# New call lists for four engines, and an out-projection by plain fp32 matmuls

## The diff under test

Three things. (1) The out-projection takes yg and the scaled W_out as they are: four plain fp32 matmuls of 256 columns for each chunk; WO, y_hi and y_lo with the calls that made them are gone, and sq gets tiles of its own. (2) The lists of TensorE, ScalarE, VectorE and GpSimd stand in another order. (3) PSUM_FILLS is dealt anew to fit. Diff, cut to its core (PSUM_FILLS and the middle of the lists are left out):

```diff
-Y_SPLIT_BY_DVE = ((1, 1),)
...
-        WO = [sb(f"wo_{part}", n_wo, F32R) for part in ("hi", "lo")]
...
-        wo2 = [w[:, :].rearrange("p (k n) -> p k n", k=NQ) for w in WO]
...
-        sq = [stage_io[:, n_wi + c * DI:n_wi + (c + 1) * DI] for c in range(TPS)]
+        sq = [sb(f"sq{c}", DI)[:, :] for c in range(TPS)]
...
-        y2 = [[sb(f"y{c}_{part}", DI, F32R) for part in ("hi", "lo")] for c in range(TPS)]
...
-        def act_wo_hi(a):
-            a.wait_ge(wo_scaled, 1)
-            for n in range(2):
-                cols = slice(n * n_wo // 2, (n + 1) * n_wo // 2)
-                ins = a.activation(WO[0][:, cols], st_wo[:, cols], ACT.Copy)
-            ins.then_inc(wo_split[0], 1)
-
-        def pool_wo_lo(g):
-            g.wait_ge(wo_split[0], 1)
-            g.tensor_tensor(WO[1][:, :], st_wo, WO[0][:, :].bitcast(F32), ALU.subtract).then_inc(wo_split[1], 1)
 
...
-        def act_y_hi(a, s, c):
-            a.wait_ge(mx["yg"], s * TPS + c + 1)
-            a.activation(y2[c][0][:, :], yg[c][:, :], ACT.Copy).then_inc(mx["yhi"], 1)
-
         def act_square(a, s, c):
             a.wait_ge(mx["yg"], s * TPS + c + 1)
-            if s == 0:
-                a.wait_ge(wo_split[1], 1)
+            if s:
+                a.wait_ge(mx["ssq"], (s - 1) * TPS + c + 1)
             a.activation(sq[c], yg[c][:, :], ACT.Square).then_inc(mx["sq"], 1)
-
-        def y_lo(eng, s, c):
-            eng.wait_ge(mx["yhi"], s * TPS + c + 1)
-            eng.tensor_tensor(y2[c][1][:, :], yg[c][:, :], y2[c][0][:, :].bitcast(F32),
-                              ALU.subtract).then_inc(mx["ylo_dve" if (s, c) in Y_SPLIT_BY_DVE else "ylo"], 1)
-
-        def y_split(eng, s, c):
-
-            by_dve = len([m for m in Y_SPLIT_BY_DVE if m <= (s, c)])
-            if (s, c) in Y_SPLIT_BY_DVE:
-                eng.wait_ge(mx["ylo_dve"], by_dve)
-            else:
-                eng.wait_ge(mx["ylo"], s * TPS + c + 1 - by_dve)
 
...
-            pe.wait_ge(wo_split[1], 1)
-            y_split(pe, s, c)
-            product(pe, dst[:, 0:D], lambda a, k: y2[c][a][:, k * P:(k + 1) * P], lambda a, k: wo2[a][:, k, :],
-                    range(NQ)).then_inc(done, 1)
+            pe.wait_ge(wo_scaled, 1)
+            pe.wait_ge(mx["yg"], s * TPS + c + 1)
+            for q in range(NQ):
+                ins = pe.matmul(dst[:, 0:D], yg[c][:, q * P:(q + 1) * P], st_wo[:, q * D:(q + 1) * D],
+                                start=(q == 0), stop=(q == NQ - 1))
+            ins.then_inc(done, 1)
...
-            for n in range(19):
+            for n in range(0, 17):
                 pe_warm(pe, n)
             pe_turn(pe, 0)
-            for n in range(19, 23):
+            for n in range(17, 23):
                 pe_warm(pe, n)
             pe_first(pe, 0, 0)
             pe_first(pe, 0, 1)
+            pe_first(pe, 0, 2)
+            pe_turn(pe, 1)
             pe_first(pe, 0, 3)
-            pe_turn(pe, 1)
-            pe_first(pe, 0, 2)
+            pe_first(pe, 1, 0)
+            pe_first(pe, 1, 1)
+            pe_second(pe, 0, 0, 0)
             pe_second(pe, 0, 1, 0)
-            pe_first(pe, 1, 0)
+            pe_second(pe, 0, 0, 1)
             pe_second(pe, 0, 1, 1)
-            pe_second(pe, 0, 0, 0)
-            pe_second(pe, 0, 0, 1)
-            pe_first(pe, 1, 1)
             pe_second(pe, 0, 1, 2)
             pe_second(pe, 0, 0, 2)
             pe_second(pe, 0, 0, 3)
             pe_second(pe, 0, 1, 3)
+            pe_first(pe, 1, 2)
+            pe_second(pe, 1, 0, 0)
+            pe_second(pe, 1, 1, 0)
+            pe_turn(pe, 2)
             pe_first(pe, 1, 3)
-            pe_second(pe, 1, 0, 0)
-            pe_first(pe, 1, 2)
-            pe_turn(pe, 2)
-            pe_second(pe, 1, 1, 0)
+            pe_bcdt(pe, 0)
+            pe_pair(pe, 0, 'X', 0)
...
+            pe_out(pe, 0, 0)
+            pe_ms(pe, 0, 0)
+            pe_out(pe, 0, 1)
+            pe_ms(pe, 0, 1)
+            pe_pair(pe, 1, 'G', 0)
+            pe_px(pe, 1, 0)
             pe_bc(pe, 1)
-            pe_ms(pe, 0, 0)
-            pe_out(pe, 0, 0)
-            pe_ms(pe, 0, 1)
+            pe_px(pe, 1, 1)
             pe_sums(pe, 1)
             pe_decay(pe, 1, 0, 1)
-            pe_out(pe, 0, 1)
-            pe_decay(pe, 1, 0, 0)
-            pe_px(pe, 1, 0)
-            pe_cpt(pe, 1)
-            pe_decay(pe, 1, 1, 1)
-            pe_px(pe, 1, 1)
-            pe_state(pe, 1)
             pe_decay(pe, 1, 1, 0)
             pe_turn(pe, 4)
-            pe_y(pe, 1, 0)
+            pe_decay(pe, 1, 1, 1)
+            pe_decay(pe, 1, 0, 0)
+            pe_state(pe, 1)
             pe_first(pe, 2, 1)
             pe_first(pe, 2, 0)
+            pe_cpt(pe, 1)
+            pe_first(pe, 2, 2)
+            pe_y(pe, 1, 0)
+            pe_first(pe, 2, 3)
             pe_y(pe, 1, 1)
-            pe_first(pe, 2, 3)
-            pe_first(pe, 2, 2)
+            pe_out(pe, 1, 0)
+            pe_out(pe, 1, 1)
             pe_ms(pe, 1, 0)
-            pe_out(pe, 1, 0)
+            pe_second(pe, 2, 1, 0)
             pe_ms(pe, 1, 1)
-            pe_out(pe, 1, 1)
-            for n in range(3):
-                pe_second(pe, 2, 0, n)
-            pe_second(pe, 2, 1, 0)
+            pe_second(pe, 2, 0, 2)
+            pe_second(pe, 2, 0, 0)
             pe_second(pe, 2, 1, 2)
+            pe_second(pe, 2, 0, 1)
+            pe_second(pe, 2, 1, 3)
+            pe_turn(pe, 5)
             pe_second(pe, 2, 1, 1)
-            pe_turn(pe, 5)
-            pe_second(pe, 2, 1, 3)
             pe_second(pe, 2, 0, 3)
-            for n in range(3):
-                pe_first(pe, 3, n)
+            pe_first(pe, 3, 0)
+            pe_first(pe, 3, 1)
+            pe_first(pe, 3, 2)
+            pe_second(pe, 3, 0, 0)
+            pe_first(pe, 3, 3)
+            pe_second(pe, 3, 0, 1)
             pe_second(pe, 3, 1, 0)
-            pe_first(pe, 3, 3)
-            pe_second(pe, 3, 0, 0)
             pe_second(pe, 3, 1, 1)
+            pe_second(pe, 3, 0, 2)
             pe_second(pe, 3, 1, 2)
-            pe_second(pe, 3, 0, 2)
-            pe_second(pe, 3, 0, 1)
             pe_second(pe, 3, 0, 3)
             pe_second(pe, 3, 1, 3)
...
+            act_wa_hi(a, 0)
+            act_xt_hi(a, 0)
+            act_wa_hi(a, 1)
             act_warm(a)
-            act_wa_hi(a, 0)
-            act_wa_hi(a, 1)
-            act_xt_hi(a, 0)
             act_wa_hi(a, 2)
+            act_hidden(a, 0, 0)
             act_wa_hi(a, 3)
-            act_hidden(a, 0, 0)
             act_hidden_hi(a, 0, 0)
+            act_hidden(a, 0, 1)
+            act_wb_hi(a, 0)
+            act_xt_hi(a, 1)
+            act_hidden_hi(a, 0, 1)
+            act_wb_hi(a, 1)
             act_bias_hi(a)
-            act_wb_hi(a, 0)
-            act_hidden(a, 0, 1)
-            act_wb_hi(a, 1)
-            act_hidden_hi(a, 0, 1)
-            act_xt_hi(a, 1)
+            act_hidden(a, 0, 2)
             act_wb_hi(a, 2)
-            act_hidden(a, 0, 2)
+            act_hidden(a, 0, 3)
...
             dve_veps(v, 0)
             dve_normed(v, 0)
             dve_wa_lo(v, 0)
+            dve_xt_lo(v, 0)
             dve_stats(v, 1, 0)
-            dve_xt_lo(v, 0)
+            dve_stats(v, 1, 1)
             dve_wa_lo(v, 1)
+            dve_moments(v, 1)
+            dve_clip(v)
+            dve_veps(v, 1)
             dve_wa_lo(v, 2)
-            dve_stats(v, 1, 1)
             dve_wa_lo(v, 3)
-            dve_moments(v, 1)
-            dve_veps(v, 1)
+            dve_normed(v, 1)
+            hidden_lo(v, 0, 0)
+            wb_lo(v, 0)
+            dve_xt_lo(v, 1)
+            hidden_lo(v, 0, 1)
+            wb_lo(v, 1)
+            dve_bias_lo(v)
             dve_gate(v, 0)
+            hidden_lo(v, 0, 2)
             dve_masks(v, 0)
-            dve_normed(v, 1)
-            wb_lo(v, 0)
-            hidden_lo(v, 0, 0)
-            dve_bias_lo(v)
-            wb_lo(v, 1)
-            hidden_lo(v, 0, 1)
-            dve_xt_lo(v, 1)
-            hidden_lo(v, 0, 2)
-            dve_clip(v)
+            dve_half(v, 0, 0)
+            dve_half(v, 0, 1)
             hidden_lo(v, 0, 3)
             dve_gate(v, 1)
-            dve_half(v, 0, 1)
-            dve_half(v, 0, 0)
             hidden_lo(v, 1, 0)
             dve_add(v, 0, 0)
             dve_add(v, 0, 1)
             dve_stats(v, 2, 1)
             dve_moments(v, 2)
             dve_veps(v, 2)
+            dve_normed(v, 2)
             hidden_lo(v, 1, 1)
             dve_masks(v, 1)
-            dve_normed(v, 2)
             dve_xt_lo(v, 2)
...
             dve_stats(v, 4, 1)
             dve_moments(v, 4)
             dve_veps(v, 4)
             dve_xdt(v, 1, 0)
+            dve_normed(v, 4)
+            dve_scan(v, 1, 0, 1)
+            dve_xt_lo(v, 4)
             dve_scan(v, 1, 0, 0)
-            dve_normed(v, 4)
+            dve_scan(v, 1, 1, 1)
+            dve_xdt(v, 1, 1)
             matrix(v, 1, 0, 0)
-            dve_scan(v, 1, 1, 1)
-            dve_xt_lo(v, 4)
```

(251 more changed lines are left out.)

12 lines of the change are left out of this document (removed), and 23 rows, old and new, of the table PSUM_FILLS.

## The computation

```python
x = x + 0.5 * ffn(layernorm(x))      # two experts, gelu / relu, 256 -> 512 -> 256 each, chosen per row by a gate
x = x + mixer(layernorm(x))
x = x + 0.5 * ffn(layernorm(x))

def mixer(h):
    zxbcdt = h @ W_in                              # gate 512, x 512, B 16, C 16, dt 8
    xBC = silu(causal_conv4(xBC, conv_w) + conv_b)
    dt = softplus(dt + dt_bias); dA = exp(-dt * exp(A_log))
    h_t = h_(t-1) * dA_t + dt_t * x_t (x) B_t;  y_t = h_t . C_t + D_skip * x_t      # 8 heads of 64
    y = y * silu(gate)
    y = y * rsqrt(mean(y * y) + eps) * norm_w
    return y @ W_out                               # 512 -> 256
```

## Baseline

| | before |
|---|---|
| time, median of 3 | 116.45 us (116.25 to 116.93) |
| profiled execution | 116.74 us, span 115.0 us (cores 112.5 to 115.0) |
| PE busy | 97.6 us, 85% |
| DVE busy | 88.3 us, 77% |
| ACT busy | 69.1 us, 60% |
| POOL busy | 48.1 us, 42% |
| chain that ended last | DVE 34%, PE 31%, DMA 12%, issue 11% |

### Its profile

How to read it: one execution, slowest core, us unless ns; L and a number is a source line. 1 busy time by engine, 2 the same in 40 slices (tenths; PEclk the granted TensorE clock), 3 DMA queues, 4 the chain that set the end, 5 groups by cost and what they waited for, 6 DMA issues and landing times.

```text
span 115.0 us, 2198 instructions; the slowest of 8 cores (112.5 to 115.0 us)
## 1 busy us (share of the span) xinstructions
PE 97.6 (85%) x769; PEld 87.8 (76%) x769; DVE 88.3 (77%) x204; ACT 69.1 (60%) x132; POOL 48.1 (42%) x56
## 2 busy tenths in 40 slices
PE   6809988699698998999864995975999999999990
PEld 4407977699698997898741994854888999999990
DVE  0517899479984699999999999999994796266451
ACT  5007697396976696789579773882447870259500
POOL 5200334099130790665990496764408552000000
PEclk9995899999999999999999999999599999999999
DMA  3899998200000000000000000000000000002002
GB/s 92 84 247 296 322 328 278 119 9 0 0 3 3 6 0 0 0 0 6 0 0 0 0 0 0 9 0 0 3 0 6 0 0 0 0 6 85 6 0 91
DMA packets 2894, 5.74 MB, mean 50 GB/s; under 512 B 450, under 2 KB 1602, under 8 KB 2756
## 3 DMA queue, kind: packets, MB, share of 16 engines
q1 hardware_dynamic: 2884, 5.61, 17.4%
HBM read 5.08 MB, written 0.52 MB: 49 GB/s over the span
## 4 chain that ended last, share of the span: by engine, by line
DVE 34%; PE 31%; DMA 12%; issue 11%; SPq 6%; ACT 3%; POOL 1%; DVEq 0%
PE bank L265 25%; DMA stage_io<-in_win 12%; DVE acc L605 5%; DVE decay L781 4%; PE bank L881 2%; DVE dec L701 2%; DVE dtv L711 2%; DVE hid_lo L501 2%; DVE X L549 2%; DVE eA L673 2%; DVE st L367 2%; ACT acc L589 1%; DVE wgr L456 1%; DVE M L798 1%; DVE dtv L668 1%
## 5 line engine op out<-in xcount | busy, mean ns | idle before, releaser
L265 PE MATMUL bank<-xt_hi,wa_hi 128*128 128x256 f32 x64 | 18.1, 304 | 0.9 <-DVE part L542 0.9
L265 PE MATMUL bank<-wb_hi,hid_hi 128*128 128x256 f32 x64 | 18.2, 284 | 0.3 <-DVE wb_lo L309 0.3
L265 PE MATMUL bank<-wb_lo,hid_hi 128*128 128x256 f32 x64 | 17.9, 279 | 0.0
L488 ACT ACTIVATE hidf<-bank,prm 128x256 f32<-128x256 f32 x32 | 13.3, 469 | 7.5 <-PE bank L265 4.9
L265 PE MATMUL bank<-wb_hi,hid_lo 128*128 128x256 f32 x64 | 17.9, 279 | 0.0
L265 PE MATMUL bank<-xt_hi,wa_lo 128*128 128x256 f32 x64 | 17.2, 290 | 0.0
L265 PEld LDWEIGHTS bank<-xt_hi,wa_hi 128*128 128x128 f32 x64 | 12.9, 202 | 2.2 <-DVE part L542 1.1
L501 DVE TENSOR_TENSOR hid_lo<-hidf,hid_hi 128x512 fp32r<-128x512 f32 x14 | 11.4, 812 | 4.2 <-ACT hid_hi L495 4.2
L265 PE MATMUL bank<-xt_lo,wa_hi 128*128 128x256 f32 x64 | 13.3, 289 | 0.9 <-DVE xt_lo L437 0.9
L605 DVE SCALAR_TENSOR_TENSOR acc<-bank,prm,acc 128x255 f32<-128x255 f32 (+5 forms) x30 | 13.6, 466 | 0.0
L265 PEld LDWEIGHTS bank<-xt_hi,wa_lo 128*128 128x128 f32 x64 | 12.8, 200 | 0.0
(11 more groups left out here) (136 smaller groups left out, 255.8 us busy)
## 6 DMA issues: line engine op xcount, KB each, us to landing
stage_io<-in_win SPq DMA_DIRECT2D x1, 1152.0 KB, 13.8
stage_ab<-in_wa SPq DMA_DIRECT2D x4, 256.0 KB, 6.8
stage_ab<-in_wb SPq DMA_DIRECT2D x2, 512.0 KB, 9.1
X<-in_x SPq DMA_DIRECT2D x4, 128.0 KB, 4.3
stage_io<-in_wout SPq DMA_DIRECT2D x1, 512.0 KB, 14.6
out<-X SPq DMA_DIRECT2D x4, 128.0 KB, 1.7
cst<-in_cst SPq DMA_DIRECT2D x1, 384.5 KB, 14.1
wgr<-in_wg SPq DMA_DIRECT2D x1, 256.0 KB, 7.5
```

Source lines behind the costliest of these rows:

```text
L265: ins = pe.matmul(dst, lhs(a, k), rhs(b, k), start=begin and n == 0, stop=end and n == len(passes) - 1)
L488: ins = a.activation(hidf[n % 2][:, m, :], src[:, m * SEQ:(m + 1) * SEQ], func, bias=prm[:, Q_B0 + 2 * p + m:Q_B0 + 2 * p + m + 1])
```

## Measured

New time over old: 0.959, so faster.

The changed kernel took 111.96 us (median) beside 116.69 us for the kernel before; the ratio is 0.959 with a 95% interval of 0.954 to 0.964, so it is 4.1% faster. The forecast was 113.0 us. Medians are over all executions, and ratios and intervals leave out slow ones, mostly with one die at a lower clock (117.58 us was one such execution of the changed kernel), so differences of a few tenths are better read from the ratios.

What follows compares the result with a forecast made beforehand. VectorE was taken to set the pace from about 36 to 80 us, TensorE from 80.12 to 112.35 us; -1.5 - 1.8 - 0.6 + 0.4 = -3.5 us gave 113.0 us, range 110.5 to 116.8 us.

Steps and rivals of the forecast that it cites:

- its two largest terms: Scan and matrix product no longer ahead of the TensorE-bound stretch, -1.8 us; clip out of VectorE's early chain, -1.5 us.
- the term that it held for a side effect: Fewer GpSimd operations beside VectorE, counted as a gain of 0.6 us.
- 0.6 us from fewer GpSimd operations beside VectorE: Beside VectorE's work, fewer GpSimd operations were to gain 0.6 us.
- The out-projection becomes dearer for TensorE, +0.4 us: Plain fp32 products cost +0.2 us a tile; two of four tiles lie in the last stretch, so +0.4 us.
- The clip of A out of VectorE's early chain, 1.5 us: Early, the 1.79 us clip moves from ahead of sequence one's last hidden_lo into the idle start; 1.5 us gained.
- Scan and matrix product behind the transposes of the last FFN, 1.8 us: Around 77 us, a 1.23 us scan and 0.61 us matrix product no longer precede the TensorE-bound stretch; 1.8 us gained.
- The way to the slower side: TensorE waits about 2 us at the last FFN's transposes; Gelu table load and misplaced waits cost 2.1 us: 117.1 us.
- two table loads said to leave ScalarE: By the new order two table loads leave, beside the chain, shortening a wait or two; no size of their own.

## Looking back

### Why the prediction was right, and which of its steps failed

The forecast was 113.0 us and faster; the measured time was 111.96 us, within the range of 110.5 to 116.8 us. The sum came out near by luck: its two largest terms failed, and the term that it held for a side effect was the main one.

**The main cause of the gain is that the operand split of the out-projection is gone, above all GpSimd's subtractions.** In the old order, with nothing but the plain out-projection in place of the split one, the kernel took 113.5 us (ratio 0.974), that is 3.0 us of the some 4.7 us. With GpSimd's four subtractions put back, unread, it took 115.7 us; with ScalarE's six copies put back instead, 113.7 us; with every split call kept and the same plain matmuls, 118.3 us. VectorE set the pace there, with a chain of operations on 16 columns. One took 1.82 us beside GpSimd's subtraction of W_out, ended with it, and took 0.16 us without it.

**"0.6 us from fewer GpSimd operations beside VectorE": right in mechanism, far too small.** It was counted as a side effect; put back by themselves, the subtractions cost 2.2 us. On the slowest core before, three small VectorE operations that met a subtraction took 1.82, 1.25 and 0.92 us where such operations otherwise take 0.16 to 0.22 us, some 3.5 us more in all. With the whole split gone, the stretch from the mixer's first transposes to those of the last FFN became 2.5 us shorter on three cores and 3.6 to 3.7 us on five. On all eight TensorE had waited some 1.6 us for VectorE, and on these five its granted clock in the 6 us around that wait was 0.50 to 0.75. The wait is gone with the split; the forecast had no term for it.

**"The out-projection becomes dearer for TensorE, +0.4 us": right, size off.** Two tiles on the last stretch took 3.72 us instead of 3.04 us, so +0.7 us. It was still a good trade, since TensorE was not what limited the kernel where the splits ran: with the plain out-projection alone, from the last FFN's transposes to the end took 35.2 to 35.6 us over the eight cores, and 35.2 to 35.9 us before.

**"The clip of A out of VectorE's early chain, 1.5 us": failed.** The forecast took a row of 1.79 us for the price of the clip and let it reach the end. That row was a wait too: the clip, an operation on 8 columns, ended at 26.75 us with GpSimd's scaling of W_out, which ended at 26.72 us, and at its new place it takes 0.14 us. With the clip moved alone, on top of the plain out-projection, the kernel took 113.6 us beside 113.5 us, and VectorE's stretch around its old place became 0.2 us shorter, because the next operation then waited 0.9 us for ScalarE and took 1.4 us instead of 0.7 us beside GpSimd's work.

**"Scan and matrix product behind the transposes of the last FFN, 1.8 us": failed as a gain at the end.** The transposes did come earlier, 38.3 to 40.6 us after the mixer's first ones, beside 41.7 us with the plain out-projection in the old order. But what is moved behind the transposes comes back as a longer stretch behind them, 36.4 to 36.7 us instead of 35.2 to 35.6 us. From the mixer's first transposes to the end, seven cores took 76.7 to 77.2 us after the change, and all eight took 76.9 to 77.3 us with the plain out-projection in the old order. Only one core of the changed kernel, which waited less at the mixer's first transposes and kept its clock there, took 74.7 us. One scan and the products moved in the old lists, with the plain out-projection, gave 121.7 us, and 114.2 us once the banks and ScalarE's list fitted, no better than 113.5 us. Within the new lists the place is needed all the same: two scans put back ahead of the transposes cost 5.8 us (117.8 us).

**The order as such.** The new lists with the split kept took 121.3 us; on its slowest core TensorE waited 4.7 us for GpSimd's low parts of y. On top of the plain out-projection the new lists are worth the last 1.5 us. Which of their moves brings those stays open. The traces say where most of them arise, ahead of the mixer's first transposes. The slowest core reached these at 34.3 us and took 77.2 us from there with the plain out-projection in the old order, and 32.9 and 77.0 us after the change. The latest core starts these at 33.2 to 33.5 us in the three traces with the new early lists (the changed kernel, that with the split kept, that with the two scans back), and at 33.9 to 34.9 us in the eight traces with the old ones. It is not evenness alone, as in three executions of each the mean span of the eight cores fell too, from 110.2 to 110.6 us with the plain out-projection in the old order to 109.1 to 109.5 us. The clip does not bring it, and no run moved another of the early calls alone; the scaling of W_out, which the clip met, is one that stands later in the new lists.

**The way to the slower side** (TensorE waits about 2 us at the last FFN's transposes, and the Gelu table load among the weight copies costs as much) did not come true: TensorE did not wait at the last FFN's transposes, first or second, and from y to its last product the chain stays on it. Nothing measured the table load by itself. This slow case added up to 117.1 us, outside the forecast's own range.

**Smaller readings.** VectorE's slices before read 9 from 40 us on, not from 36 us (4 and 6 stand between 34.5 and 40.3 us). Of two table loads said to leave ScalarE, one did: ten in the trace of before, nine after (core 0).

### What to carry to other kernels

Before a helper operation is called free because its engine has slack, lay its rows beside those of the engine that sets the pace: a small VectorE operation whose end falls on the end of a GpSimd operation is waiting for it, and here the cheapest cure was to delete the helper, at 0.7 us on TensorE. The same look is due before a long row is counted as a gain: an operation of 0.14 us stood in the chain with 1.79 us, and moving it gave 0.2 us. A move in one engine's list is not a change by itself; the buffers it fills and the lists that empty them must move along, or an earlier start of 1 us becomes a loss of 8 us, as here. Read a chain on a core that was not late too, since part of what the slowest core shows may be only its lateness.

### What the runs showed of the hardware

- A VectorE operation on 16 columns (0.16 us alone) lasted up to 1.82 us beside a GpSimd operation that reads SBUF and ended within 0.04 us of it, in the cases shown. A convolution tap, which reads one operand from PSUM and one from SBUF, kept its 0.47 us beside GpSimd's subtraction for y that started at 69.07 us in the kernel before. The Trainium skill, page "SBUF — State Buffer", section "Who interferes with whom", says that a VectorE instruction with at most one SBUF input, outside the two-port modes, does not contend with GpSimd; the tap's row agrees.
- In the kernel before TensorE waited some 1.6 us for VectorE's state on every core. On three cores its granted clock from 60 to 66 us was 1.00, on five 0.50 to 0.75. The product behind the wait took 1.10 us on core 0 (clock 1.00) and 2.04 us on core 3 (0.50).
- One plain fp32 product of 256 columns took 3.72 / 8 = 0.47 us in the chain, three fp32r products of the same columns 1.52 / 4 = 0.38 us.
- In the changed kernel TensorE waited 1.6 and 0.8 us at the mixer's first transposes on core 0, and its granted clock in the 6 us from 33 us was 0.72 of 2.4 GHz, so part of it at 1.2 GHz. On core 4 it waited 0.2 us there and kept clock 1.00. The stretch between the mixer's first and second transposes took 17.3 and 15.2 us, and 17.2 to 17.4 us on the six other cores; before the change it took 14.4 to 14.5 us on all eight. Windows of the two cores, core 0 first (us, then busy us of PE, PEld, DVE, ACT, POOL, and the clock):

```profile
33.00:39.00 6.00, 5.20 (x32) 5.16 (x32) 3.69 (x6) 3.10 (x6) 1.93 (x2) 0.72 0.00 0
```

```profile
33.00:39.00 6.00, 5.70 (x45) 5.32 (x46) 4.66 (x12) 4.86 (x11) 4.33 (x3) 1.00 0.02 4
```
